# A chain of running sums over 1024 steps, split into a forward and a backward chain that are joined at the end

### What does this kernel compute?

```python
N, E, D = 3125, 100000, 256
scores = jnp.sum(q[dst] * k[src], axis=-1) * scale
scores = scores + (edge_weight[:, None] @ we + be)[:, 0]
seg_max = jax.ops.segment_max(scores, dst, num_segments=n)
exp_s = jnp.exp(scores - seg_max[dst])
denom = jax.ops.segment_sum(exp_s, dst, num_segments=n)
attn = exp_s / jnp.maximum(denom[dst], 1e-12)
out = jax.ops.segment_sum(v[src] * attn[:, None], dst, num_segments=n)
...
```

### What was edited?

Each group now holds one step of a forward chain (k = 0: step 0, 1, 2, ...) and one of a backward chain (k = 1: step 1023, 1022, ...). A sum reads the sum of the same chain in the group before. One more sum joins the chains after the last group. `step_col`, which says which step a slot does, `keep_tab`, and the row numbers are worked out for that order: a window's whole sum now lies at its last step in the forward chain or at its first step in the backward one. The wait ahead of the first fetches of `adj` counts about twice as many groups.

```diff
--- before.py
+++ after.py
@@ -188,7 +188,7 @@
         c_row = view(SLOTS)
 
         code_tab, nval_tab = (tables[:, i * SLOTS * SUB:(i + 1) * SLOTS * SUB] for i in range(2))
-        keep_tab = tables[:, 2 * SLOTS * SUB:2 * SLOTS * SUB + SLOTS]
+        keep_tab = tables[:, 2 * SLOTS * SUB:2 * SLOTS * SUB + SLOTS + 1]
 
         h = view(2 * D, TILE).rearrange("p (s d) -> p s d", s=2)
         hT, qs = (view(2 * KH * TILE).rearrange("p (s k t) -> p s k t", s=2, k=KH) for _ in range(2))
@@ -260,6 +260,7 @@
         cidx = sb("cidx", [P, SUB, SBLK], U32)
         wneg = sb("wneg", [P, SBLK])
         wcnt = sb("wcnt", [P, NW // TILE])
+        wfirst = sb("wfirst", [P, NW // TILE])
         arowf = sb("arowf", [P, NT])
         arow = sb("arow", [P, NT], U32)
         gidx = sb("gidx", [P, 2], U32)
@@ -674,7 +675,8 @@
             pool.wait_ge(q_stored[1], 16 * (NT // 2))
 
 
-            last_group = (2 * TILE // WIN + NS - 2) // GROUP
+            last_group = 2 * TILE // WIN + NS - 2
+            assert last_group < NG
             early_rows = (last_group + 1) * GROUP * WIN
             for q in range(STAGES):
                 pool.wait_ge(stored[q], 32 * (last_group // RING + 1))
@@ -995,6 +997,14 @@
 
             dve.wait_ge(consts_set, NCONST)
 
+            half, odd, sign, top = (wneg[:, q:q + 1] for q in range(4))
+            rounded(half, win_col[:, 0:1], 0.5, -0.25)
+            od(V_.scalar_tensor_tensor(odd, half, -2.0, win_col[:, 0:1], ALU.mult, ALU.add))
+            od(V_.tensor_scalar(sign, odd, -2.0, 1.0, ALU.mult, ALU.add))
+            od(V_.tensor_scalar_mul(top, odd, float(SLOTS - 1)))
+            od(V_.tensor_scalar(step_col[:, :], step_col[:, :], odd, 0.5, ALU.subtract, ALU.mult))
+            od(V_.tensor_scalar(step_col[:, :], step_col[:, :], sign, top, ALU.mult, ALU.add))
+
             i1 = iota_row[0:1, :]
             od(V_.tensor_tensor(cmp_o[0:1, 0:P], i1, i1, ALU.mult))
             rounded(cmp_o[0:1, P:2 * P], cmp_o[0:1, 0:P], 1.0 / P, 0.0)
@@ -1086,16 +1096,22 @@
             for b in range(NWB):
                 od(V_.tensor_scalar(cmp_s[0:TILE, :], s_row[0:TILE, :], win_col[0:TILE, b:b + 1], None, ALU.is_le))
                 od(V_.tensor_reduce(wcnt[0:TILE, b:b + 1], cmp_s[0:TILE, :], AX, ALU.add))
+                od(V_.tensor_scalar(cmp_s[0:TILE, :], s_row[0:TILE, :], win_col[0:TILE, b:b + 1], None, ALU.is_lt))
+                od(V_.tensor_reduce(wfirst[0:TILE, b:b + 1], cmp_s[0:TILE, :], AX, ALU.add))
             od(V_.tensor_tensor(wcnt[0:TILE, :], wcnt[0:TILE, :], win_col[0:TILE, :], ALU.add))
-            od(V_.tensor_scalar(wcnt[0:TILE, :], wcnt[0:TILE, :], -1.0, float(WIN), ALU.add, ALU.mult))
+            od(V_.tensor_scalar(wcnt[0:TILE, :], wcnt[0:TILE, :], -1.0, 2.0 * WIN, ALU.add, ALU.mult))
+            od(V_.tensor_tensor(wfirst[0:TILE, :], wfirst[0:TILE, :], win_col[0:TILE, :], ALU.add))
+            od(V_.tensor_scalar(wfirst[0:TILE, :], wfirst[0:TILE, :], -1.0, float(SLOTS // 2), ALU.add, ALU.max))
+            od(V_.tensor_scalar(wfirst[0:TILE, :], wfirst[0:TILE, :], -2.0 * WIN, float((2 * SLOTS - 1) * WIN), ALU.mult, ALU.add))
+            od(V_.tensor_tensor(wcnt[0:TILE, :], wcnt[0:TILE, :], wfirst[0:TILE, :], ALU.min))
             rounded(win_of[:, :], iota_row[0:TILE, 0:TILE], 1.0 / WIN, 0.5 / WIN - 0.5)
             for q in range(WIN):
-                ins = V_.tensor_scalar(pick[:, q, :], win_of[:, :], float(q * (TILE // WIN)), step_col[0:TILE, 0:1], ALU.add,
+                ins = V_.tensor_scalar(pick[:, q, :], win_of[:, :], float(q * (TILE // WIN)), win_col[0:TILE, 0:1], ALU.add,
                                        ALU.is_equal)
             ins.then_inc(last_set, 1)
 
-            rounded(pmod[:, :], step_col[:, 0:1], 1.0 / WIN, 0.5 / WIN - 0.5)
-            od(V_.scalar_tensor_tensor(pmod[:, :], pmod[:, :], -float(WIN), step_col[:, 0:1], ALU.mult, ALU.add))
+            rounded(pmod[:, :], win_col[:, 0:1], 1.0 / WIN, 0.5 / WIN - 0.5)
+            od(V_.scalar_tensor_tensor(pmod[:, :], pmod[:, :], -float(WIN), win_col[:, 0:1], ALU.mult, ALU.add))
             dve.wait_ge(spread_ps, 1)
             od(V_.tensor_scalar_add(arowf[0:TILE, :], bank[0][0:TILE, 0:NT].rearrange("p (q b) -> p b q", q=WIN),
                                     pmod[0:TILE, 0:1]))
@@ -1104,8 +1120,10 @@
             for c in range(0, SLOTS, 512):
                 n = min(512, SLOTS - c)
                 od(V_.tensor_copy(c_row[:, c:c + n], bank[c // 512][:, 0:n]))
-            od(V_.memset(keep_tab[:, 0:1], 0.0))
-            V_.tensor_tensor(keep_tab[:, 1:SLOTS], c_row[:, 1:SLOTS], c_row[:, 0:SLOTS - 1],
+            od(V_.memset(keep_tab[:, 0:GROUP], 0.0))
+            od(V_.tensor_tensor(keep_tab[:, 2:SLOTS:2], c_row[:, 2:SLOTS:2], c_row[:, 0:SLOTS - 2:2], ALU.subtract))
+            od(V_.tensor_tensor(keep_tab[:, 3:SLOTS:2], c_row[:, 1:SLOTS - 2:2], c_row[:, 3:SLOTS:2], ALU.subtract))
+            V_.tensor_tensor(keep_tab[:, SLOTS:SLOTS + 1], c_row[:, SLOTS - 1:SLOTS], c_row[:, SLOTS - 2:SLOTS - 1],
                              ALU.subtract).then_inc(keep_set, 1)
 
             for b in range(SBLK):
@@ -1144,21 +1162,24 @@
                 if j % 2 == 0:
                     wait_from(dve, stored[r // 2], 32 * ((BODY // RING) * i + j // RING))
                 for k in range(GROUP):
-                    first = isinstance(g, int) and g == 0 and k == 0
-                    if k:
-                        dve.wait_ge(sum_ord, g * (GROUP - 1) + k)
-                    elif not first:
-                        dve.wait_ge(sums_ready, g)
-                    prev = stage[0:TILE, r, k - 1, :] if k else stage[0:TILE, (r - 1) % RING, GROUP - 1, :]
+                    first = isinstance(g, int) and g == 0
+                    last = isinstance(g, int) and g == NG - 1
+                    if not first:
+                        dve.wait_ge(sums_ready if k else sum_ord, g)
+                    prev = stage[0:TILE, (r - 1) % RING, k, :]
                     ps = product_bank(j)[0:TILE, k * LO:(k + 1) * LO]
                     if first:
                         ins = V_.tensor_copy(stage[0:TILE, r, k, :], ps)
                     else:
                         ins = V_.scalar_tensor_tensor(stage[0:TILE, r, k, :], prev,
                                                       keep_tab[0:TILE, bass.ds(g * GROUP + k, 1)], ps, ALU.mult, ALU.add)
-                    ins.then_inc(sum_ord if k < GROUP - 1 else sums_ready, 1)
+                    ins.then_inc(sum_ord if k == 0 or last else sums_ready, 1)
                     if not (isinstance(i, int) and i == TURNS - 1 and j > BODY - STAGES):
                         one_hot(g + STAGES - 1, (q - 1) % STAGES, k, j + STAGES - 1)
+                if last:
+                    dve.wait_ge(sum_ord, NG + 1)
+                    V_.scalar_tensor_tensor(stage[0:TILE, r, 1, :], stage[0:TILE, r, 0, :], keep_tab[0:TILE, SLOTS:SLOTS + 1],
+                                            stage[0:TILE, r, 1, :], ALU.mult, ALU.add).then_inc(sums_ready, 1)
 
             turns(dve, sums)
 
@@ -1361,7 +1382,7 @@
                 V_.tensor_tensor(in_slot[:, c, :], iota_row[0:TILE, 0:P].unsqueeze(1).to_broadcast(shape),
                                  pos[:, c].unsqueeze(2).to_broadcast(shape), ALU.is_equal).then_inc(placed, 1)
 
-            od(V_.tensor_scalar(owner[0:MB, :], tincl[0:MB, :], step_col[0:MB, 0:1], None, ALU.is_le))
+            od(V_.tensor_scalar(owner[0:MB, :], tincl[0:MB, :], win_col[0:MB, 0:1], None, ALU.is_le))
             od(V_.tensor_reduce(own[0:MB, :], owner[0:MB, :], AX, ALU.add))
             V_.tensor_scalar_min(own_i[0:MB, :], own[0:MB, :], NEXP - 1.0).then_inc(own_set, 1)
```

### What does the profiler show before the change?

How to read it: one execution, slowest core, us unless ns; L and a number is a source line. 1 busy time by engine, 2 the same in 40 slices (tenths; PEclk the granted TensorE clock), 3 DMA queues, 4 the chain that set the end, 5 groups by cost and what they waited for, 6 DMA issues and landing times.

```text
span 1660.8 us, 40803 instructions
## 1 busy us (share of the span) xinstructions
PE 1512.3 (91%) x9862; PEld 1314.1 (79%) x9862; DVE 1069.5 (64%) x2995; ACT 920.9 (55%) x2928; POOL 724.7 (44%) x1149
## 2 busy tenths in 40 slices
PE   5979999999999999995999999999999979965976
PEld 5968888988898898894888888888888869953544
DVE  7725888888888888885455554555445557984221
ACT  4748999999999999982333333333333335520111
POOL 0046777777777777770011110111101006743554
PEclk9989999999999999997999999999999989975897
DMA  8263444444444444445221112211222121114663
GB/s 191 39 180 78 109 109 112 108 112 108 111 110 110 112 107 113 108 115 148 82 82 69 66 75 83 80 67 67 77 83 77 64 56 34 61 62 133 181 181 93
DMA packets 220683, 164.30 MB, mean 99 GB/s; under 512 B 45887, under 2 KB 212748, under 8 KB 217411
## 3 DMA queue, kind: packets, MB, share of 16 engines
q1 hardware_dynamic: 189690, 96.79, 23.7%
q0 software_dynamic: 16544, 57.40, 9.9%
q10 hardware_dynamic: 14400, 9.55, 2.0%
HBM read 82.33 MB, written 85.50 MB: 101 GB/s over the span
## 4 chain that ended last, share of the span: by engine, by line
PE 67%; DVE 14%; issue 9%; DMA 4%; DVEq 2%; ACT 2%; another core or an unknown queue 1%; POOL 1%; ACTq 0%; POOLq 0%; SPq 0%
PE bank L1527 17%; PE bank L1494 13%; PE bank L1515 13%; DVE arena L1157 7%; DVE arena L1130 4%; PE bank L1534 4%; PE bank L1478 3%; PE bank L1559 3%; PE bank L1415 3%; PE bank L1567 3%; DMA arena<-rows_dram,arena 2%; PE bank L1616 1%; PE bank L1628 1%; DMA arena<-adj,gidx 1%; PE bank L1625 1%
## 5 line engine op out<-in xcount | busy, mean ns | idle before, releaser
L833 ACT ACTIVATE arena<-bank,tables 128x128 f32<-128x128 f32 x2048 | 562.2, 375 | 43.8 <-PE bank L1478 43.1
L1494 PEld LDWEIGHTS bank<-arena 128*125 128x125 f32 x4096 | 536.4, 188 | 61.7 <-ACT arena L833 39.8
L1494 PE MATMUL bank<-arena 128*125 128x128 f32 x4096 | 559.3, 275 | 21.7 <-DVE arena L1130 10.0
L667 POOL TENSOR_SCALAR arena<-iota_row,held 128x125 f32<-128x125 f32 x768 | 465.1, 620 | 132.3 <-PE bank L1494 129.3
L1157 DVE SCALAR_TENSOR_TENSOR arena<-arena,tables,bank 125x128 f32<-125x128 f32 x1023 | 350.8, 343 | 93.9 <-DVE arena L1157 90.3
L1527 PE MATMUL bank<-V,arena 125*125 125x256 f32 x1250 | 297.6, 383 | 5.6 <-ACT arena L859 5.6
L859 ACT COPY arena<-bank 125x500 f32<-125x500 f32 (+1 forms) x175 | 90.7, 532 | 382.2 <-PE bank L1534 382.2
L1130 DVE TENSOR_TENSOR arena<-iota_row,tables 128x250 f32<-128x250 f32 x640 | 267.6, 418 | 9.0 <-issue 8.8
L1527 PEld LDWEIGHTS bank<-V,arena 125*125 125x125 f32 x1250 | 224.0, 189 | 38.2 <-ACT arena L859 10.3
L687 POOL COPY gidx<-arow 125x1 uint32 (+1 forms) x25 | 37.4, 1496 | 463.3 <-DVE wk_sb L1198 463.2
L1198 DVE CUSTOM_DVE_ANT_0 arena<-arena 125x3200 f32<-125x3200 f32 x25 | 87.3, 3494 | 222.6 <-ACT arena L842 222.6
(11 more groups left out here) (240 smaller groups left out, 1596.3 us busy)
## 6 DMA issues: line engine op xcount, KB each, us to landing
adj<-arena SPq DMA_DIRECT2D x256, 224.0 KB
adj<-arena SPq DMA_DIRECT2D x256, 26.0 KB
q_dram<-arena ACTq DMA_DIRECT2D x25, 125.0 KB
wq_sb<-q_dram SPq DMA_DIRECT2D x25, 125.0 KB, 7.8
rows_dram<-tables SPq DMA_DIRECT2D x25, 125.0 KB
rows_dram<-x SPq DMA_DIRECT2D x25, 125.0 KB
arena<-term_rows SPq DMA_DIRECT2D x192, 8.0 KB
V<-in_x SPq DMA_DIRECT2D x5, 560.0 KB
```

The lines of the kernel that those rows point to most:

```text
L667: ins = nc.gpsimd.tensor_scalar(Xs[:, j % STAGES, k, :], iota_row[:, 0:TILE], held[:, h, c:c + 1], None, ALU.is_equal)
L833: ins = nc.scalar.activation(Ys[:, q, k, :], dist_bank(j)[:, k * LO:(k + 1) * LO], ACT.Relu, scale=nval_tab[:, bass.ds(i, 1)])
L1494: ins = mm(o, Xs[:, j % STAGES, k, :], Ys[:, j % STAGES, k, :], start=(k % SUB == 0), stop=(k % SUB == SUB - 1))
```

### What were the times without the change?

| what | value |
|---|---|
| time, median of 3 runs | 1657.39 us (1656.35 to 1664.37) |
| the profiled execution's own time; its span | 1662.56 us; 1660.8 us |
| staircase, first one-hot to last product | about 135 to 747 us of the span |
| TensorE busy, share of the span | 91% |
| VectorE busy, share of the span | 64% |
| ScalarE busy, share of the span | 55% |
| GpSimd busy, share of the span | 44% |
| ScalarE's `Ys`, L833, 2048 of them | 562.2 us busy |
| VectorE's sums, L1157, 1023 of them | 350.8 us busy, 93.9 us idle ahead of them |
| VectorE's one-hots, L1130, 640 of them | 267.6 us busy |

### What happened to the run time?

New time over old: 0.9713, so faster.

| what | before | after |
|---|---|---|
| time, median | 1657.55 us | 1610.18 us |
| ratio, 95% interval | | 0.9713 (0.9698 to 0.9727) |
| span of the profiled execution | 1660.8 us | 1609.9 us |
| first to last distance matmul | 138.9 to 743.1 us, 604.2 us | 139.2 to 694.7 us, 555.5 us |
| the same for a group (511 gaps) | 1.182 us | 1.087 us |

The change made the kernel 2.9% faster, by 47.4 us. The staircase alone became 48.7 us shorter, and the rest of the span stayed within 2.2 us. The two profiled executions took 1662.56 and 1611.67 us, 5.0 and 1.5 us above the medians, so the spans can't be compared more closely than that.

The account below looks back on a forecast made before the run. VectorE's sums waiting for the sum before held groups at 1.187 us; without that, TensorE and ScalarE bound at 1.10 us. 1657.4 - 45 + 2 = 1614, plus some for remaining stalls: 1617 us, range 1606 to 1636.

Parts of the forecast that it names:

- The gaps come from VectorE, not from TensorE and ScalarE waiting on each other.: Loop of 512 groups: VectorE's sum-to-sum waits hold it at 1.187 us; otherwise about 1664 us, slower given 0.03.
- The gain of 512 x (1.187 - 1.10) = 45 us.: Loop of 512 groups: falls from 1.187 us a group to the 1.10 us of TensorE and ScalarE, saving 45 us.
- The preparations, swallowed by a wait of 20.87 us: VectorE before the loop: about 6 us of added compares and reductions fit in its 20.87 us wait for row numbers.
- other additions at 2 us: On the path: two strided subtractions, small operations at the start and the joining sum may cost 2 us.
- The 3 us for stalls that stay.: Loop: stalls remain as three engines run with little slack, raising the forecast from 1614 to 1617 us.

### Why was the prediction right?

The forecast was 1617 us, 1606 to 1636, by a gain of 45 us in the staircase; measured are 1610.18 us for 1657.55 us, ratio 0.9713 (0.9698 to 0.9727). The direction, the place and the mechanism were right, and three terms were too cautious.

**The cause.** In the staircase, the loop that builds the table, VectorE carries out its sums and one-hots in the order of the program, and each sum waited for the sum issued just ahead of it. Where nothing lay between the two, the second began 0.57 to 0.60 us behind the first, with VectorE idle for 0.23 to 0.25 us of that; with a one-hot between, nothing was idle. Before, nothing lay between three times in four groups, a group being two steps. The starts add up: three groups of (0.57 to 0.60) + 0.26 + 0.33 us and one of 0.26 + 0.33 + 0.26 + 0.33 us are 4.66 to 4.75 us, and 4 x 1.182 = 4.73 us were measured. TensorE needs 4 x 1.087 = 4.35 us for the same four groups, so it stood still for 0.38 us. With two chains in turns, the sum that is read lies two sums back, and two neighbouring sums start 0.26 us apart. VectorE needs about 3 x 0.33 us less, and TensorE runs through. What shows it is one run: the changed kernel, with each sum made to wait for the sum just before it in place of the one that it reads, took 1660.32 us, the kernel before on the same chip 1658.57 us (ratio 1.0009, 0.9992 to 1.0025), and had the same 189 waits in 300 us, 47.7 for 47.6 us.

**"The gaps come from VectorE, not from TensorE and ScalarE waiting on each other."** Right. The profile did show the long waits at ScalarE (22.3 us, for TensorE) and at TensorE's weight loads (20.9 us, for ScalarE), and only 5.0 us of TensorE waiting for VectorE. That reads best as one wait handed round: TensorE stood still for want of a one-hot (once its products began 0.15 us behind the end of VectorE's one-hot), its next distance matmul was late, and ScalarE waited for that. With the order of the sums changed all of these went, and with the old waits put back in place of the new ones all of them came back.

**The gain of 512 x (1.187 - 1.10) = 45 us.** The gain was 48.7 us, from 604.2 to 555.5 us. The term that was mis-sized is the floor: 1.10 us a group was ScalarE's busy time in the kernel before, and it fell to 556.0/512 = 1.086 us when it no longer waited. The distance matmuls, 1.09 us apart whenever nothing was late, gave the better figure. That ScalarE isn't the floor is measured: with one of its four operations in a group cut to a quarter of its columns, it had 15 us less to do, and the time stayed at 1612.06 us. VectorE isn't either, since it could take a wait more for nothing. TensorE is what is left; that it is the floor was not tested by giving it less to do.

**The preparations, swallowed by a wait of 20.87 us, and other additions at 2 us.** The first half was right: that wait shrank to 14.27 us and the work behind it began 0.18 us later. The second was too much: the first one-hot of the staircase came 0.23 us later, and the span outside the staircase did not grow (1056.6 us before, 1054.4 us after).

**The 3 us for stalls that stay.** None stayed: behind the first groups, no gap between distance matmuls is over 1.09 us. Beyond the forecast, the slack was measured: one wait between neighbouring sums in four groups, put back, costs nothing (1612.16 us), two cost 16 us of the staircase (1625.08 us), three cost all. Each takes 0.31 to 0.34 us from VectorE, its idle time and the overlap of 0.09 us that neighbours have without it. So VectorE needs about 4.73 - 3 x 0.33 = 3.74 us for four groups with none; one makes 4.07 us, which is under TensorE's 4.35 us, and two make 4.40 us, which is just over. The 4.47 us measured with two hold a longer gap once in 16 groups, of which the cause stays open.

**What the forecast did not say.** It named the wait as the cause, beside a VectorE busy for 1.00 us a group. Work was as much a part of it: in the kernel before, with its single chain, VectorE's one-hots cut to 8 of 125 columns alone brought the time to 1617.24 us. Only the sum of both was over the limit: taking away the work alone gave 604.2 - 561.2 = 43 us of the staircase, the waits alone 48.7 us.

### What carries over to other kernels?

Where an engine's own instructions form a chain, look at the idle time ahead of them that is ended by the same line, and add up the distances from start to start over one period, not the idle times: if they make more than the period of the engine that should be the bound, put an independent instruction between each pair of dependent ones, for instance from a second chain. What it pays is the excess over the bound, not the total of the waits: 90.3 us of VectorE's waits for itself went, and 48.7 us came of it. And when a wait is put in or moved, count the wait instructions too: 1022 more of them cost 18 us here.

### What was not expected of the hardware?

- One more wait on VectorE ahead of each sum, with its value worked out from the loop's register, cost time where VectorE was the bound: 1022 of them took the staircase from 604.5 to 622.6 us, 18 ns each on average. Two thirds of that fell into one gap in 16 groups, which grew from 1.61 to 2.03 us; elsewhere it was about 7 ns a wait. How much of it is the wait and how much the register work was not separated. Where VectorE had slack, 128 of them (one in four groups) cost nothing.
- A wait for the operation just issued on the same engine is not free on VectorE: two sums with nothing between start 0.57 to 0.60 us apart when the second waits for the first, and 0.26 us apart when it doesn't; a sum and a one-hot, in either order, start 0.26 to 0.33 us apart. The Trainium skill (page "VectorE: DVE Perf Modes", section "The DRAIN you can't avoid") reports copies in a row that took the same time with a semaphore after each and with one after the last only. The Trainium skill's same page, in its section "Rules for kernel authors", says to minimize the number of operations, not of semaphores. This case's traces don't agree for sums of 0.34 us that depend on each other: with no operation fewer, taking these waits away made the kernel 2.9% faster.
